# Spreading the QR pivot rows over the partitions by DMA in place of products with ones

### What is the reference?

```python
ada = silu(c) @ W_ada + b_ada
shift_msa, scale_msa, gate_msa, shift_mlp, scale_mlp, gate_mlp = split(ada, 6)
x = x + gate_msa * attention(modulate(layernorm(x), shift_msa, scale_msa), W_qkv, b_qkv, W_proj, b_proj)
h = modulate(layernorm(x), shift_mlp, scale_mlp)
x = x + gate_mlp * (gelu(h @ W_fc1 + b_fc1) @ W_fc2 + b_fc2)
U, _ = qr(P)                       # 288 x 64
R = expm(skew(silu(c) @ W.T + b))  # 64 x 64 for each sequence
z = x @ U
x = x + (z @ R - z) @ U.T
```

### Which lines change?

Row k and row 64 + k of `elim` are read by two DMAs that SyncE issues in each step, each one row of one partition read 128 times, into `pivot_rows`. GpSimd signals the end of each update after a drain. The masked copy, the products with ones, the PSUM copies, the matrices of ones and a few one-column tiles go; the sign's input is copied by GpSimd, and a drain stands after the root. The PSUM bank of the products becomes the sixth bank of attention's ring and the eighth of the MLP's. The gate loads are unrolled into SyncE's order between the steps, behind three steps in attention and two in the MLP.

```diff
-    def pe(self, pe, k):
-
-        pe.wait_ge(self.chosen, k + 1)
-        pe.matmul(self.bank[:, 0:P], self.st.ones_top[:], self.picked[:], start=True, stop=True)
-        pe.matmul(self.bank[:, P:self.W], self.st.ones_low[:], self.picked[:, 0:RK],
-                  start=True, stop=True).then_inc(self.spread, 1)
-
-    def act(self, act, k):
-
-        act.wait_ge(self.spread, k + 1)
-        act.copy(self.gram_k[:], self.bank[:, bass.ds(k, 1)])
-        act.copy(self.square_k[:], self.bank[:, bass.ds(k + P, 1)]).then_inc(self.copied, 1)
-        act.copy(self.rows[:], self.bank[:, 0:self.W]).then_inc(self.copied, 1)
+
+    def sp(self, sp, k):
+
+        el = self.st.elim
+        sp.wait_ge(self.ready, k + 1)
+        sp.dma_start(self.rows[:, 0:P], el[k:k + 1, :].unsqueeze(1).to_broadcast([1, P, P])).then_inc(self.spread, 16)
+        sp.dma_start(self.rows[:, P:self.W], el[RK + k:RK + k + 1, 0:RK].unsqueeze(1).to_broadcast([1, P, RK])
+                     ).then_inc(self.spread, 16)
+
+    def begin(self, pool):
+        pool.drain().then_inc(self.ready, 1)
 
     def pool(self, pool, k):
 
         st, el = self.st, self.st.elim
-        pool.tensor_tensor(self.picked[:], el[:], st.ident2[:, bass.ds(k, 1)].to_broadcast([P, P]), ALU.mult
-                           ).then_inc(self.chosen, 1)
-        pool.wait_ge(self.copied, 2 * k + 1)
-        pool.tensor_tensor(self.root[:], self.gram_k[:], st.powers[:, 0:1], ALU.pow)
+        pool.tensor_tensor(self.below_k[:], el[:, bass.ds(k, 1)], st.below[:, bass.ds(k, 1)], ALU.mult)
+        pool.wait_ge(self.spread, 32 * (k + 1))
+        pool.tensor_copy(self.square_k[:], self.rows[:, bass.ds(k + P, 1)])
+        pool.tensor_tensor(self.root[:], self.rows[:, bass.ds(k, 1)], st.powers[:, 0:1], ALU.pow)
+        pool.drain()
         pool.tensor_scalar(self.sign2[:], self.square_k[:], 0.0, st.half2[:], ALU.is_ge, ALU.mult)
-        pool.tensor_tensor(self.below_k[:], el[:, bass.ds(k, 1)], st.below[:, bass.ds(k, 1)], ALU.mult)
         pool.drain()
...
         pool.tensor_tensor(self.part[:], self.rows[:, P:self.W], self.weight[:].to_broadcast([P, RK]), ALU.mult)
-        pool.tensor_tensor(self.part_k[:], self.square_k[:], self.weight[:], ALU.mult)
         pool.drain()
         pool.tensor_tensor(self.rows[:, 0:RK], self.rows[:, 0:RK], self.part[:], ALU.add)
-        pool.tensor_tensor(self.pivot[:], self.gram_k[:], self.part_k[:], ALU.add)
         pool.drain()
-        pool.tensor_tensor(self.inv[:], self.pivot[:], st.powers[:, 1:2], ALU.pow)
+        pool.tensor_tensor(self.inv[:], self.rows[:, bass.ds(k, 1)], st.powers[:, 1:2], ALU.pow)
...
         pool.tensor_tensor(el[:], el[:], self.update[:], ALU.add)
-        pool.drain()
+        pool.drain().then_inc(self.ready, 1)
...
-        banks = m.banks("att_ps", 5)
+        banks = m.banks("att_ps", 6)
...
-            gate_loads(sp, nc, io, 0, gate, gate_in, added)
+            for g in range(GROUPS):
+                for i in range(steps(g)):
+                    if i == 3:
+                        gate_load(sp, io, 0, gate, gate_in, added, g)
+                    elim.sp(sp, step_of(g, i))
...
-        jobs = Jobs(m, "mlp", m.banks("mlp_ps", 7), [("fc1", f) for f in range(FT)] + ln + [("fc2", p) for p in range(GP)], ln, done_before=ln)
+        jobs = Jobs(m, "mlp", m.banks("mlp_ps", 8), [("fc1", f) for f in range(FT)] + ln + [("fc2", p) for p in range(GP)], ln, done_before=ln)
```

More of the change, by code:

```diff
@@ L305, in _ @@
             pool.wait_ge(consts, 17)
-            pool.memset(st.ones_top[:], 0.0).then_inc(consts, 1)
+            pool.memset(st.minus_half[:], -0.5).then_inc(consts, 1)
             pool.wait_ge(consts, 18)
-            pool.memset(st.ones_top[0:RK, :], 1.0).then_inc(consts, 1)
+            pool.memset(st.powers[:, 0:1], 0.5).then_inc(consts, 1)
             pool.wait_ge(consts, 19)
-            pool.memset(st.ones_low[:], 0.0).then_inc(consts, 1)
+            pool.memset(st.powers[:, 1:2], -1.0).then_inc(consts, 1)
             pool.wait_ge(consts, 20)
-            pool.memset(st.ones_low[RK:P, :], 1.0).then_inc(consts, 1)
+            pool.memset(silu_r[CR:CR + 1, :], 1.0).then_inc(consts, 1)
             pool.wait_ge(consts, 21)
-            pool.memset(st.minus_half[:], -0.5).then_inc(consts, 1)
+            pool.memset(st.elim[:, RK:P], 0.0).then_inc(consts, 1)
             pool.wait_ge(consts, 22)
[L316 to L323, removed]
             pool.affine_select(out=st.elim[0:RK, RK:P], in_=st.elim[0:RK, RK:P], compare_op=ALU.not_equal, fill=1.0,
@@ L415, in _ @@
             pe.wait_ge(silu_step, 4)
-            pe.wait_ge(consts, 27)
+            pe.wait_ge(consts, 23)
             for t in range(3):
@@ L661, in __init__ @@
         self.st = st
-        self.picked = m.sb("picked", [P, P])
         self.rows = m.sb("pivot_rows", [P, self.W])
@@ L670, in __init__ @@
         self.update = m.sb("update", [P, P])
-        self.gram_k = m.sb("gram_k", [P, 1])
         self.square_k = m.sb("square_k", [P, 1])
-        self.part_k = m.sb("part_k", [P, 1])
-        self.pivot = m.sb("pivot", [P, 1])
         self.below_k = m.sb("below_k", [P, 1])
-        self.chosen = m.sem("pivot_chosen")
+        self.ready = m.sem("pivot_ready")
         self.spread = m.sem("pivot_spread")
-        self.copied = m.sem("pivot_copied")
-    def use(self, bank):
-        self.bank = bank
@@ L709, in pool @@
         pool.drain()
-        pool.wait_ge(self.copied, 2 * k + 2)
         pool.tensor_tensor(self.part[:], self.rows[:, P:self.W], self.weight[:].to_broadcast([P, RK]), ALU.mult)
-        pool.tensor_tensor(self.part_k[:], self.square_k[:], self.weight[:], ALU.mult)
         pool.drain()
         pool.tensor_tensor(self.rows[:, 0:RK], self.rows[:, 0:RK], self.part[:], ALU.add)
-        pool.tensor_tensor(self.pivot[:], self.gram_k[:], self.part_k[:], ALU.add)
         pool.drain()
-        pool.tensor_tensor(self.inv[:], self.pivot[:], st.powers[:, 1:2], ALU.pow)
+        pool.tensor_tensor(self.inv[:], self.rows[:, bass.ds(k, 1)], st.powers[:, 1:2], ALU.pow)
         pool.drain()
@@ L937, in wait_acts, with gate_load @@
         eng.wait_ge(self.lo_ready, 3 * (self.count(of) + 1))
-def gate_loads(sp, nc, io, which, gate, loaded, used):
+def gate_load(sp, io, which, gate, loaded, used, g):
     src = io["gates"].rearrange("(q b) s c -> b s q c", b=2)
[L943 to L948, removed]
+    sp.wait_ge(used, g * GP + 1)
+    for b in range(2):
+        sp.dma_start(gate[L * b:L * (b + 1), :, :],
+                     src[b, which, g * GP:(g + 1) * GP, :].unsqueeze(0).to_broadcast([L, GP, C])
+                     ).then_inc(loaded, 16)
 def attention(nc, st, io, elim):
@@ L960, in attention @@
         o_t = Split(m, "o_t", TG)
-        banks = m.banks("att_ps", 5)
+        banks = m.banks("att_ps", 6)
         scores = ctx.enter_context(nc.psum_tensor("scores", [P, 2, BANK], F32))
-        elim.use(m.banks("elim_ps", 1)[0])
         T = H // 4
@@ L1006, in step_of, with steps @@
         def step_of(g, i):
-            return g * ELIM_ATT + (i - 1 if is_last(g) and i > 2 else i)
+            return g * ELIM_ATT + i
+        def steps(g):
+            return ELIM_ATT - is_last(g)
         block = ctx.enter_context(nc.Block())
@@ L1029, in body @@
                 norm.root(pool, following(g))
-                for i in range(ELIM_ATT):
-                    if not (is_last(g) and i == 2):
-                        elim.pool(pool, step_of(g, i))
+                for i in range(steps(g)):
+                    elim.pool(pool, step_of(g, i))
+            elim.begin(pool)
             for_groups(pool, body)
@@ L1091, in body @@
                 exponential(g, 1)
-                elim.act(act, step_of(g, 0))
                 take_prob_t(g, 1)
@@ L1095, in body @@
                 exponential(g, 2)
-                elim.act(act, step_of(g, 1))
                 jobs.wait_full(act, g, ("k", 3))
@@ L1101, in body @@
                 if ahead:
-                    elim.act(act, step_of(g, 2))
                     take_q(0, g)
                 take_prob_t(g, 3)
-                elim.act(act, step_of(g, 3))
                 if ahead:
@@ L1116, in body @@
                     take_q(1, g)
-                elim.act(act, step_of(g, 4))
             for_groups(act, body)
@@ L1295, in body @@
                 project_qk(("k", 2), g)
-                elim.pe(pe, step_of(g, 0))
                 weigh_v(g, 0)
@@ L1302, in body @@
                 project_qk(("k", 3), g)
-                elim.pe(pe, step_of(g, 1))
                 weigh_v(g, 1)
@@ L1309, in body @@
                     project_qk(("q", 0), g)
-                    elim.pe(pe, step_of(g, 2))
                 weigh_v(g, 2)
@@ L1316, in body @@
                     score(g + 1, 0, g)
-                elim.pe(pe, step_of(g, 3))
                 weigh_v(g, 3)
@@ L1324, in body @@
                     project_qk(("k", 1), g)
-                elim.pe(pe, step_of(g, 4))
```

(24 more changed lines are left out.)

### What did one profiled run look like?

One profiled execution on the slowest core, in us unless ns is written; L12 is line 12 of the kernel. 1 busy time (PEld: TensorE's weight loads), 2 busy tenths in 40 slices (PEclk: granted clock), 3 DMA queues, 4 the chain that ended last, 5 costly groups with the idle time before them and its releaser, 6 DMA issues. The chain is left out here.

```text
span 962.6 us, 17940 instructions
## 1 busy us (share of the span) xinstructions
PE 870.2 (90%) x5737; PEld 760.5 (79%) x5737; DVE 579.2 (60%) x1312; ACT 420.5 (44%) x959; POOL 420.9 (44%) x985
## 2 busy tenths in 40 slices
PE   5806997799999999999999998899999999997997
PEld 1406997698989898998989898798899889975554
DVE  3793645465867667584857677557645755632443
ACT  0423685445355545455344554534532543341330
POOL 1125376025453544444354445555565546563000
PEclk9855999989999999999999999999999999997997
DMA  6943001100101010000001010410110011010122
GB/s 187 299 139 44 1 0 30 39 1 1 26 1 25 0 25 0 0 25 0 25 0 25 0 25 1 70 25 0 25 25 1 24 25 25 0 26 1 49 74 74
DMA packets 35087, 32.67 MB, mean 34 GB/s; under 512 B 13896, under 2 KB 33996, under 8 KB 34994
## 3 DMA queue, kind: packets, MB, share of 16 engines
q1 hardware_dynamic: 30834, 27.59, 11.3%
q10 hardware_dynamic: 4224, 4.72, 1.4%
HBM read 25.34 MB, written 6.96 MB: 34 GB/s over the span
## 5 line engine op out<-in xcount | busy, mean ns | idle before, releaser
L704 POOL TENSOR_TENSOR root<-gram_k,powers 128x1 f32<-128x1 f32 x64 | 39.8, 622 | 244.2 <-ACT square_k L695 244.2
L1235 PE MATMUL scores<-k_t,q_diag 128*128 128x64 f32 x1024 | 120.2, 276 | 1.9 <-ACT q_diag L1042 1.9
L1235 PEld LDWEIGHTS scores<-k_t,q_diag 128*128 128x128 f32 x1024 | 118.1, 193 | 4.2 <-ACT q_diag L1042 2.8
L1064 ACT COPY prob_t<-att_ps 128x512 f32<-128x512 f32 x64 | 34.5, 589 | 150.1 <-PE att_ps L1245 150.0
L825 PE MATMUL mlp_ps<-h_parts,w_hi 128*128 128x512 f32 x288 | 91.4, 398 | 1.9 <-DVEq L758 1.9
L825 PE MATMUL att_ps<-h_parts,wqk_hi 128*128 128x512 f32 x256 | 87.7, 425 | 4.5 <-issue 4.5
L1442 PE MATMUL mlp_ps<-w_hi,g_hi 128*128 128x288 f32 x288 | 85.1, 295 | 0.0
L1444 PE MATMUL mlp_ps<-w_hi,g_lo 128*128 128x288 f32 x288 | 84.9, 295 | 0.0
L1443 PE MATMUL mlp_ps<-w_lo,g_hi 128*128 128x288 f32 x288 | 84.7, 294 | 0.0
L1399 DVE TENSOR_TENSOR g_lo<-g,g_hi 128x512 fp32r<-128x512 f32 x72 | 49.7, 713 | 46.0 <-ACT g_hi L1381 46.0
L1042 ACT COPY q_diag<-att_ps 32x512 f32<-32x512 f32 x128 | 73.8, 576 | 5.8 <-PE att_ps L825 4.6
(11 more groups left out here) (241 smaller groups left out, 2110.0 us busy)
## 6 DMA issues: line engine op xcount, KB each, us to landing
gate<-gates SPq DMA_DIRECT2D x32, 288.0 KB, 4.6
x<-in_x_dram ACTq DMA_DIRECT2D x8, 576.0 KB, 7.9
out_dram<-x SPq DMA_DIRECT2D x8, 576.0 KB, 3.0
l_room<-in_L_cond_W_dram SPq DMA_DIRECT2D x1, 2268.0 KB
ada_room<-in_L_cond_W_ada_dram SPq DMA_DIRECT2D x1, 1728.0 KB
stage<-in_L_cond_W_fc_dram SPq DMA_DIRECT2D x1, 1296.0 KB
ada_room<-in_L_cond_W_fc_dram SPq DMA_DIRECT2D x2, 576.0 KB
skew_dram<-l1t_room SPq DMA_DIRECT2D x1, 1024.0 KB, 6.8
```

What stands on the lines that cost most here:

```text
L704: pool.tensor_tensor(self.root[:], self.gram_k[:], st.powers[:, 0:1], ALU.pow)
L1235: mm = pe.matmul(scores[:, i, tok], q_diag[:, t % 2, i, s, :, :], k_t[:, t % 2, tok], start=True, stop=True)
```

### How long did it take before?

| what | value |
|---|---|
| time, median of 3 runs | 963.16 us (958.05 to 963.98) |
| span of the profiled execution | 962.6 us |
| PE busy | 870.2 us (90%) |
| DVE busy | 579.2 us (60%) |
| ACT busy | 420.5 us (44%) |
| POOL busy | 420.9 us (44%) |
| DMA bytes | 32.67 MB, mean 34 GB/s |
| mean granted TensorE clock | 0.952 |

### Did it help?

Change in run time: -3.7%.

The changed kernel takes 928.0 us (median of 4 runs, 924.03 to 930.44) against 963.57 us for the kernel before in the same runs: ratio 0.9633, 95% interval 0.9576 to 0.969, that is 3.7% faster. The profiled execution takes 924.3 us.

The account below looks back on a forecast made before the run. GpSimd's elimination chain was taken to pace attention and MLP: 1.3 us more a step, 83 us over 64 steps, partly offset by TensorE's saving, taken as 60 us net: 1020 us, range 936 to 1065.

Parts of the forecast that it names:

- the length of the trip: Each elimination step, from update to next root: two DMAs with semaphores take 5.9 us in place of 4.2.
- the landing of the rows: Each step's DMA of a row spread over partitions: lands after 4.6 us, taken from the nearest transfer, over 64 partitions.
- small savings: GpSimd in each elimination step: about 0.4 us saved by three small operations and a drain more.
- The pacing itself: Attention and MLP: GpSimd paces both, each next LayerNorm root standing behind the steps; 1.3 us a step more, 83 us.
- the forecast's counter-case: Small on-chip transfers land in 2 to 3 us, TensorE stays in front: about 938 us; faster by over 1% had 0.36.
- TensorE hardly waits for banks: PSUM rings of attention and MLP: the extra bank frees little; no size given.
- The cap of 31 us: Most that can go: products on TensorE, 24 us over 64 steps, and 7.6 us of waiting for the masked copy.

### Why was the prediction wrong?

**The main cause of the gain.** TensorE sets the pace of both stages, and the kernel got 3.7% faster because the two products of each step left TensorE's order and attention's ring got a sixth bank; the DMA path, though no shorter than what it replaced, still fits into the length of the stages. Taken back step by step in separate runs: with the old number of PSUM banks alone the ratio to the kernel before went from 0.9633 to 0.9727, about 9 us; with the products on TensorE again as well, unread and with nobody waiting, to 0.9956, 22 us more (957.4 us, where the kernel before took 959.5 us). ScalarE's copies added nothing that shows (0.993). So bank and products together make nearly the whole gain. The split holds for this order of taking back: a pair of products fills part of a bank wait, as shown below.

**The step that failed: the length of the trip.** The forecast took 4.6 us for the landing of the rows, from the broadcast of the gates, 0.7 us for the second issue and 0.6 us for the rest: 5.9 us from an update to the next root, 1.3 us a step more than before after small savings, and so a slower kernel. Measured, the update ends at 414.98 and the root starts at 419.44: 4.46 us. The second transfer is issued 0.56 us behind the first and lands after 3.6 us; the rest is 0.3 us. The landing was the term that was most off, by 1.0 us: the gates come from DRAM, 288 KB, and were the wrong stand-in for 64 and 32 KB inside SBUF. Small transfers inside SBUF do land sooner, after 1.8 us with every partition reading a row of its own; reading one partition's row 128 times put 1.9 us on top for the first transfer (3.7 us). How much of the gates' 4.6 us is DRAM and how much is size, no run shows. A whole step then takes 9.16 us.

**The pacing itself was sound, at another length.** The forecast said that GpSimd would set the pace of both stages, since each LayerNorm root stands behind the steps. With a 4.46 us trip it does not: in attention GpSimd waits 4.64 us in each group of 48.9 us for VectorE's variance. With four more small GpSimd operations in each step, which made a step 1.2 us longer in attention and 1.5 us in the MLP, nearly as long as forecast, the roots waited no more, a group of attention took 53.3 us, a group of the MLP 36.3 us in place of 31.9, and the kernel took 998.6 us, 4% slower than the kernel before. So the consequence was priced nearly right (1020 us forecast); the trip was not. The margin is thinner than the wait of 4.64 us: the next step's rows travel during it, and from an update's end to the next step's root, across the wait, it is 5.91 us, only 1.45 us more than the trip alone. That is 0.3 us a step in attention, and in the MLP there is none.

**A shorter trip buys nothing in the two stages.** With every partition reading a row of its own in place of one partition's row 128 times, the landing fell from 3.7 to 1.8 us (the factor is then not computed), and the profiled span was 924.6 us against 924.3: attention took 411.6 us against 411.5, and the last MLP product started at 833.6 us against 833.4. Only the rotation started earlier, at 836.4 us against 841.0, and in this one execution a lower clock there took that back. In both stages TensorE sets the pace, which is what the forecast's counter-case said (938 us if the transfers land in 2 to 3 us, with a trip of at most 4.3 us). They landed later than that, but issue and the rest were shorter than counted, so that the trip came to 4.46 us, and TensorE stayed in front, in attention by 0.3 us a step.

**"TensorE hardly waits for banks" was wrong.** The forecast gave the extra bank no worth, because the list of waits showed none. With five banks and no products TensorE waited 8.5 us for ScalarE's copy of q to free a bank, in 16 pieces of about 0.5 us inside the products with V, and attention took 423.4 us against 411.5. These are two places in each group, and there the product with V, 16 matmuls, took 2.43 and 2.50 us to the next start, where the changed kernel needs 1.74. In the kernel before, with the same five banks, it took 2.04 and 2.10 us: less than half of that loss, and none of it marked as waiting. There a pair of products, 0.39 us, stands just ahead of the product with V; that it fills a part of the wait for the bank is inferred, from the same 2.04 and 2.09 us with the products put back. First the kernel before, then the changed kernel:

```profile
467.35 2.20 PE L1257 MATMUL att_ps<-va,prob_t 128*128 128x74 f32 x16
469.39 1.47 PE L892 MATMUL att_ps<-ident,ln_xn 128*128 128x128 f32 x12
```

```profile
490.76 1.90 PE L1232 MATMUL att_ps<-va,prob_t 128*128 128x74 f32 x16
492.50 1.47 PE L866 MATMUL att_ps<-ident,ln_xn 128*128 128x128 f32 x12
```

**The cap of 31 us was too low.** It was 0.37 us a step for the products and 7.6 us of waiting for the masked copy, with nothing for the bank; the gain was 35.6 us. The products' size was right: 0.36 us a pair, when put back, and 11.0 us in attention. The waiting came out at 10.1 us in attention, by what is left between the kernel before (444.4 us) and the kernel with bank, products and copies taken back (434.3 us). Of that, 8.5 us are 1.2 us in each of seven groups, which took 53.0 us against 51.8 and hold one wait of 1.0 us each. Another 1.4 us came in one group, where TensorE's clock fell after the wait. The kernel before, TensorE's timeline and then two stretches (PE, PEld, DVE, ACT, POOL busy, granted clock, DMA share, GB/s):

```profile
488.16 0.49 PE L687 MATMUL elim_ps<-picked,ones_top 128*128 128x128 f32 x2 [1.01 <-POOL picked L701]
```

```profile
488.60:490.40 1.80, 1.80 (x19) 1.80 (x18) 0.60 (x3) 1.45 (x5) 1.01 (x3) 1.00 0.00 0
490.40:493.50 3.10, 3.10 (x9) 2.34 (x9) 1.66 (x8) 1.22 (x3) 2.17 (x8) 0.51 0.00 0
```

After 1.01 us of idle time and a stretch at full clock, the four product terms for k ran at 0.51 of full speed, the 1.2 GHz level: 3.12 us where the changed kernel takes 1.72 us (462.11 to 463.83). That group took 54.4 us, the others 53.0. In attention 11.9 + 11.0 + 10.1 = 33.0 of the 32.9 us, but the last term is what the other two leave, so the sum proves nothing; that it is waits and clock is read from the trace, and no run isolated it. In the time it does not show: with products and copies taken back the MLP, to the rotation's start, took 276.0 us against 268.6 us in the kernel before, and the medians are 958.7 and 959.5 us.

**The MLP gave back most of its share.** There 25 pairs of products, about 9 us, left TensorE. The last MLP product started 258.3 us into the stage in place of 264.9, 6.6 us earlier; TensorE's waits for VectorE's last low parts before the second product grew from 2.0 to 6.1 us. The start of the rotation then took back 3.9 us: TensorE waits 7.3 us for it in place of 3.4, because the last MLP product starts at 833.4 us and the last update only at 838.9 us. That leaves 2.7 us for the stage.

### What carries over to other kernels?

A transfer on a serial chain has to be priced by a row with the same ends and the same size; one out of DRAM does not stand for one inside SBUF. When a chain beside the bottleneck gets longer or shorter, compare it with the length of the stage that hides it, step by step, and do not take an engine's wait for slack when a transfer runs during it: here 0.3 us a step were left in attention and nothing in the MLP, and 1.2 to 1.5 us more a step turned a gain of 3.7% into a loss of 4%. A list of waits that shows no wait for a buffer does not prove that the ring is deep enough; the distance between starts can hold it.

### What did the runs show of the hardware?

Reading one partition's row 128 times doubles the landing: 64 KB took 3.7 us from one partition and 1.8 us from 128, with the same bytes to the same places, so 1.9 us more.

The Trainium skill, page "SBUF — State Buffer", section "Door 1: The DMA port swizzle (why `[64,N]` ≈ `[32,N]`)", has four neighbouring partitions behind one port of about 27 GB/s, by which 64 KB from one partition would take an estimated 2.4 us; the direction agrees, and the measured 1.9 us is somewhat less. The same page, section "The DMA setup-cost knee (why "@ 1 MiB" ≠ asymptote)", gives each transfer a roughly fixed 2 us; the 1.8 us from 128 partitions agrees with that.

In the kernel before TensorE's clock was at 0.51 from about 490.4 us on, behind a wait that ended at 488.16 us and 1.8 us of work at full clock; the like waits of six other groups, 1.00 to 1.01 us each, among them those ending at 435.18 and 542.56 us, had no such stretch behind them. What makes the difference is open.

The rotation took 91.4 and 88.2 us in the two profiles where TensorE had waited 2.5 us for its start (products put back, each partition reading its own row), with stretches of 10 us at 0.80 to 0.84 of full clock; in the five others, where it had waited 3.4 to 15.5 us, it took 81.9 to 83.4 us. One profile of each kernel does not show whether the wait decides it.
